# An LSTM in split fp16: half of wx_hi on GpSimd, early work reordered, and six steps of h in fp32 instead of seven

### Which function is being tuned?

```python
# x (32, 128, 512); h0 = cond_1024 (32, 512); Wx, Wh (512, 2048); b (2048); fp32
xz = einsum('ntd,dk->ntk', x, Wx) + b
def step((h, c), xz_t):
    z = xz_t + h @ Wh
    ai, af, ao, ag = split(z, 4, axis=1)
    i, f, o, g = sigmoid(ai), sigmoid(af), sigmoid(ao), tanh(ag)
    c = f * c + i * g
    h = o * tanh(c)
    return (h, c), h
# scan over the 128 steps from (h0, 0)
out = x + hs
```

### What was edited?

The h product of step 6 becomes three fp16 products (N32 = 6), while its x product stays in fp32 (NX32 = 7); ScalarE multiplies the finished fp32 tile by the common scale in between. Pieces 4 to 7 of wx_hi are made by GpSimd. In an fp16 x product x_lo by wx_hi comes ahead of x_hi by wx_lo, and wx_lo is waited for by piece. The splits of VectorE and ScalarE in the first five steps stand in another order, and the chain of scales has fewer instructions. Declarations of semaphores are left out below.

```diff
@@ -41,7 +41,8 @@
     SW = 4 * C * XB
     TW = KC // 2 * NS * H2
     AHEAD = 5
-    N32 = 7
+    N32 = 6
+    NX32 = 7
     NA = 24
     W = NS * G
     XM = 8
...
@@ -100,8 +101,10 @@
         w_scale = [scl[:, 0:1], scl[:, 1:2]]
         inv_w = [scl[:, 2:3], scl[:, 3:4]]
 
-        s_x, s_h, s_both, x_scale, h_scale, z_unscale, h_unscale, inv_x = (
-            [scl[:, 4 + 8 * r + i:5 + 8 * r + i] for r in range(2)] for i in range(8))
+        s_both, x_scale, h_scale, z_unscale, h_unscale = (
+            [scl[:, 6 + 5 * r + i:7 + 5 * r + i] for r in range(2)] for i in range(5))
+        x_and_h_scale = [scl[:, 7 + 5 * r:9 + 5 * r] for r in range(2)]
+        x_share, h_share = scl[:, 4:5], scl[:, 5:6]
 
         h0_loaded = sem("h0_loaded")
         bias_loaded = sem("bias_loaded")
...
@@ -183,7 +189,7 @@
 
         def split_count(t):
 
-            return 1 + (t - N32 + 1) // C
+            return 1 + (t - NX32 + 1) // C
 
         block = ctx.enter_context(nc.Block())
 
...
@@ -239,9 +245,11 @@
                     if i < KC:
                         product_kc(u, x_hi, w_hi[0], u * XC, i, False)
                     elif i < 2 * KC:
-                        product_kc(u, x_hi, w_lo[0], u * XC, i - KC, False)
+                        product_kc(u, x_lo, w_hi[0], u * XC, i - KC, False)
                     else:
-                        product_kc(u, x_lo, w_hi[0], u * XC, i - 2 * KC, False)
+                        if t == NX32:
+                            pe.wait_ge(w_lo_ready[0], NP // KC * (i - 2 * KC + 1))
+                        product_kc(u, x_hi, w_lo[0], u * XC, i - 2 * KC, False)
 
             def h_part(t, u, k):
 
...
@@ -324,7 +332,7 @@
                     product_kc(t, x_all, w32[0], t * XC, kc, False)
 
             pe.wait_ge(h0_loaded, 16)
-            done = XU * N32
+            done = XU * NX32
             for t in range(LOOP0 * U):
                 if t == 0:
                     for kc in range(KC):
...
@@ -342,14 +350,18 @@
                     if t == N32:
                         pe.wait_ge(w_hi_ready[1], NP)
                         pe.wait_ge(w_lo_ready[1], NP)
+                    if t < NX32:
+                        pe.wait_ge(rescaled, t - N32 + 1)
                     h_part(t, t % U, t // C - Q0 + 1 if t >= TS and t % C == 1 else None)
-                if t + AHEAD < N32:
+                if t + AHEAD < NX32:
                     pe.wait_ge(seeded, t + AHEAD + 1)
-                    product((t + AHEAD) % U, x_all, w32[0], (t + AHEAD) * XC, False)
-                else:
-                    if t + AHEAD == N32:
-                        pe.wait_ge(w_hi_ready[0], NP)
-                        pe.wait_ge(w_lo_ready[0], NP)
+                    mm = product((t + AHEAD) % U, x_all, w32[0], (t + AHEAD) * XC, False)
+                    if t + AHEAD >= N32:
+                        mm.then_inc(x_whole, 1)
+                else:
+                    if t + AHEAD == NX32:
+                        pe.wait_ge(wx_hi_rest, NP // 2)
+                        pe.wait_ge(w_hi_ready[0], NP // 2)
 
                     for i in range(XU if t < LAG else XU - 1 if t < TS - 4 else XU // 3):
                         if done < XU * min(TS, t + AHEAD + 1):
...
@@ -449,6 +461,18 @@
                 nc.scalar.activation(x_hi[:, t % U * XC:(t % U + n) * XC], x_all[:, t * XC:(t + n) * XC], ACT.Copy,
                                      scale=x_scale[r]).then_inc(xs_hi, 1)
 
+            def wh_half(first, end):
+                for p in range(first, end):
+                    s = slice(p * PIECE, (p + 1) * PIECE)
+                    nc.scalar.activation(w_hi[1][:, s], w32[1][:, s], ACT.Copy,
+                                         scale=w_scale[1]).then_inc(w_hi_ready[1], 1)
+
+            def rescale(i):
+
+                act.wait_ge(x_whole, i + 1)
+                u = (N32 + i) % U
+                nc.scalar.activation(z[u][:, :], z[u][:, :], ACT.Copy, scale=s_both[0]).then_inc(rescaled, 1)
+
             def t_half(i, piece):
                 s = slice(piece * TW // 2, (piece + 1) * TW // 2)
                 src = wx_block(*((0, 1), (0, 0), (1, 1), (1, 0))[i], piece)
...
@@ -486,28 +510,35 @@
                 gates(t, t % U, 1.0 if t < N32 else unscale_reg,
                       None if t + 1 < N32 else h_scale[0 if t + 1 < NA else 1])
                 act.wait_ge(o_ready, t + 1)
-                if t == 0:
-                    for n in range(NXA):
-                        x_mean(n)
+                if t == 1:
                     act.wait_ge(wh_magn_ready, KC)
-                if 1 <= t < 5:
-                    if t == 1:
-                        act.wait_ge(w_scale_ready, 2)
-                    for p in range(2 * t - 2, 2 * t):
-                        s = slice(p * PIECE, (p + 1) * PIECE)
-                        nc.scalar.activation(w_hi[1][:, s], w32[1][:, s], ACT.Copy,
-                                             scale=w_scale[1]).then_inc(w_hi_ready[1], 1)
-
-                if t + U < N32:
+                    act.wait_ge(w_scale_ready, 2)
+                    wh_half(0, 2)
+                    act.wait_ge(scales_ready, 1)
+                    x_half(NX32, 1, 0)
+                elif t >= 2 and t % C == 0 and t + U < TS:
+                    r = 0 if t + U < NA else 1
+                    act.wait_ge(scales_ready, r + 1)
+                    x_half(t + U, C, r)
+
+                if t + U < NX32:
                     seed(t % U, 1.0)
                 elif t + U < TS:
                     r = 0 if t + U < NA else 1
                     act.wait_ge(scales_ready, r + 1)
                     seed(t % U, s_both[r])
-                if t == 1:
-                    x_half(N32, 1, 0)
-                elif t >= 2 and t % C == 0 and t + U < TS:
-                    x_half(t + U, C, 0 if t + U < NA else 1)
+                if t == 0:
+                    for n in range(NXA):
+                        x_mean(n)
+                elif t == 1:
+                    wh_half(2, 3)
+                elif t == 2:
+                    wh_half(3, 5)
+                elif t == 3:
+                    wh_half(5, 8)
+                elif t == 4:
+                    for i in range(NX32 - N32):
+                        rescale(i)
                 if 5 <= t < 12:
                     for n in range(NXA + 2 * (t - 5), min(NXA + 2 * (t - 4), NX)):
                         x_mean(n)
...
@@ -581,11 +612,16 @@
                 power(n)
                 link(nc.vector.tensor_scalar(inv_w[n], pow2[:, n:n + 1], W_ROOM[n], None, ALU.mult))
                 nc.vector.reciprocal(w_scale[n], inv_w[n]).then_inc(w_scale_ready, 1)
+
+                link(nc.vector.tensor_scalar((x_share, h_share)[n], inv_w[n], (X_ROOM, 2.0 ** -15)[n], None, ALU.mult))
                 dve.wait_ge(w_scale_ready, n + 1)
 
             def split_lo(n, p):
                 s = slice(p * PIECE, (p + 1) * PIECE)
-                dve.wait_ge(w_hi_ready[n], p + 1)
+                if n == 0 and p >= NP // 2:
+                    dve.wait_ge(wx_hi_rest, p - NP // 2 + 1)
+                else:
+                    dve.wait_ge(w_hi_ready[n], p + 1)
                 nc.vector.scalar_tensor_tensor(out=w_lo[n][:, s], in0=w32[n][:, s], scalar=w_scale[n],
                                                in1=w_hi[n][:, s], op0=ALU.mult,
                                                op1=ALU.subtract).then_inc(w_lo_ready[n], 1)
...
@@ -597,13 +633,10 @@
 
             def common_scales(r):
                 power(2 + r)
-                link(nc.vector.tensor_scalar(inv_x[r], pow2[:, 2 + r:3 + r], X_ROOM, None, ALU.mult))
-                link(nc.vector.tensor_tensor(s_x[r], inv_x[r], inv_w[0], ALU.mult))
-                link(nc.vector.tensor_scalar(s_h[r], inv_w[1], 2.0 ** -15, None, ALU.mult))
-                link(nc.vector.tensor_tensor(z_unscale[r], s_x[r], s_h[r], ALU.max))
+                link(nc.vector.scalar_tensor_tensor(out=z_unscale[r], in0=pow2[:, 2 + r:3 + r], scalar=x_share,
+                                                    in1=h_share, op0=ALU.mult, op1=ALU.max))
                 link(nc.vector.reciprocal(s_both[r], z_unscale[r]))
-                link(nc.vector.tensor_tensor(x_scale[r], s_both[r], inv_w[0], ALU.mult))
-                link(nc.vector.tensor_tensor(h_scale[r], s_both[r], inv_w[1], ALU.mult))
+                link(nc.vector.tensor_scalar(x_and_h_scale[r], scl[:, 2:4], s_both[r], None, ALU.mult))
                 nc.vector.reciprocal(h_unscale[r], h_scale[r]).then_inc(scales_ready, 1)
                 dve.wait_ge(scales_ready, r + 1)
 
...
@@ -764,13 +797,11 @@
             dve.wait_ge(wx_magn_ready, KC)
             nc.vector.tensor_reduce(most[:, 0:1], w_magn[0][:, :], AX.X, ALU.max).then_inc(most_ready, 1)
             weight_scale(0)
-            for p in range(NP):
+            for p in range(NP // 2):
                 s = slice(p * PIECE, (p + 1) * PIECE)
```

(39 more changed lines are left out.)

### Where does the old version spend its time?

How to read it: one execution, slowest core, us unless ns; L and a number is a source line. 1 busy time by engine, 2 the same in 40 slices (tenths; PEclk the granted TensorE clock), 3 DMA queues, 4 the chain that set the end, 5 groups by cost and what they waited for, 6 DMA issues and landing times.

```text
span 672.0 us, 38500 instructions
## 1 busy us (share of the span) xinstructions
PE 654.9 (97%) x15736; PEld 425.7 (63%) x15736; DVE 521.3 (78%) x2449; ACT 416.0 (62%) x1464; POOL 1.9 (0%) x8
## 2 busy tenths in 40 slices
PE   7989999999999999999999999999999999999994
PEld 2323444444667777776777777777777767777762
DVE  3977787788787878778787878878787877878764
ACT  2575895775666666566666656666665656666552
POOL 0000000000000000000000000000000000000000
PEclk9999999999999999999999999999999999999999
DMA  8970000000000000000000000000000000000000
GB/s 326 414 290 10 18 10 19 18 12 18 20 12 20 16 16 8 16 16 11 12 16 16 8 16 16 15 8 16 16 8 16 16 16 8 16 16 8 18 19 17
DMA packets 13154, 26.20 MB, mean 39 GB/s; under 512 B 1456, under 2 KB 9904, under 8 KB 12080
## 3 DMA queue, kind: packets, MB, share of 16 engines
q1 hardware_dynamic: 13104, 25.50, 10.1%
HBM read 17.10 MB, written 8.39 MB: 38 GB/s over the span
## 4 chain that ended last, share of the span: by engine, by line
PE 87%; DVE 8%; DMA 2%; ACT 2%; issue 1%; SPq 0%; POOL 0%; ACTq 0%; DVEq 0%
PE z L224 53%; PE z L266 33%; DMA wx<-in_wx 2%; DVE wx_lo L589 1%; DVE c L633 1%; DVE wx_hi L769 1%; DVE wh_lo L589 1%; ACT wh_hi L498 1%; DVE ig L627 1%; DVE c L622 1%; ACT ifo L391 0%; DVE wx_magn L762 0%; DVE cT L638 0%; DVE oT L652 0%; ACT z L405 0%
## 5 line engine op out<-in xcount | busy, mean ns | idle before, releaser
L391 ACT ACTIVATE ifo<-z 128x128 f32<-128x128 f32 x256 | 71.8, 281 | 189.3 <-PE z L224 186.9
L266 PE MATMUL z<-wh,wx 128*32 128x256 f16 x4800 | 148.8, 273 | 0.0
L622 DVE TENSOR_TENSOR c<-ifo,c 128x64 f32<-128x64 f32 x256 | 57.6, 225 | 103.8 <-ACT ifo L391 103.4
L266 PEld LDWEIGHTS z<-wh,wx 128*32 128x32 f16 x4800 | 131.1, 97 | 10.7
L224 PE MATMUL z<-wh_hi,hT_hi 128*32 128x512 f16 x1936 | 126.2, 380 | 5.5 <-DVE hT_hi L675 5.5
L224 PE MATMUL z<-wh_lo,hT_hi 128*32 128x512 f16 x1936 | 125.9, 379 | 0.0
L224 PE MATMUL z<-wh_hi,hT_lo 128*32 128x512 f16 x1936 | 125.9, 379 | 0.0
L266 PE MATMUL z<-wx_hi,wx 128*32 128x256 f16 x2400 | 112.1, 273 | 0.0
L402 ACT ACTIVATE tanhcT<-cT 128x64 f32<-128x64 f32 x256 | 65.8, 257 | 39.8 <-DVE cT L638 34.7
L224 PEld LDWEIGHTS z<-wh_hi,hT_lo 128*32 128x32 f16 x1936 | 53.7, 97 | 50.7
L224 PEld LDWEIGHTS z<-wh_lo,hT_hi 128*32 128x32 f16 x1936 | 53.7, 97 | 50.7
(11 more groups left out here) (79 smaller groups left out, 790.4 us busy)
## 6 DMA issues: line engine op xcount, KB each, us to landing
out_y<-y SPq DMA_DIRECT2D x64, 128.0 KB, 1.7
x_all<-in_xT SPq DMA_DIRECT2D x15, 512.0 KB, 15.9
wx<-in_wx SPq DMA_DIRECT2D x4, 1024.0 KB, 11.6
wh<-in_wh SPq DMA_DIRECT2D x4, 1024.0 KB, 18.8
x_all<-in_xT SPq DMA_DIRECT2D x1, 320.0 KB, 3.1
bias_raw<-in_bias SPq DMA_DIRECT2D x1, 256.0 KB, 2.8
x_all<-in_xT SPq DMA_DIRECT2D x1, 192.0 KB, 21.6
hT<-in_h0T SPq DMA_DIRECT2D x1, 64.0 KB, 15.1
```

The lines of the kernel that those rows point to most:

```text
L266: mm = pe.matmul(z[u][j * B:(j + 1) * B, part * H2:(part + 1) * H2], a[:, first + i * B:first + (i + 1) * B], b(i, j), start=False, stop=True,
L391: nc.scalar.activation(ifo_if[:, :, s], z_if[:, :, s], ACT.Sigmoid, scale=unscale).then_inc(if_ready, 1)
L622: nc.vector.tensor_tensor(c[:, s], ifo[:, HS + s.start:HS + s.stop], c[:, s], ALU.mult).then_inc(fc_ready, 1)
```

### What were the times without the change?

| | |
|---|---|
| median of 3 runs | 673.38 us (672.88 to 673.88) |
| profiled execution | 673.82 us, span 672.0 us |
| TensorE busy | 654.9 us (97%) |
| VectorE busy | 521.3 us (78%) |
| ScalarE busy | 416.0 us (62%) |
| GpSimd busy | 1.9 us (0%) |
| mean granted clock of TensorE | 0.999 of full speed |
| chain that ended last, by engine | PE 87%, DVE 8%, DMA 2%, ACT 2% |

### What happened to the run time?

The edit cost 1.9% of the run time.

The changed kernel takes 684.97 us (683.71 to 687.11) where the kernel before, measured again beside it, takes 673.13 us (671.08 to 673.88). The ratio is 1.0186, with a 95% interval of 1.0164 to 1.0207: 11.8 us slower, where 4 us faster were forecast. The profiled execution took 683.71 us, span 681.9 us.

A forecast was written before the change was run, and what follows sets the result against it. TensorE was taken to bound the kernel, busy without a break from about 70 us. Closing 4.1 us of early gaps, less 1.0 of new ones, plus 0.86 from fp16 gave 4.0 us off 673.4: 669.4 us, range 668.5 to 671.3.

The forecast's parts named there:

- The step that failed: GpSimd's pieces of wx_hi: up to about 4 us a piece costs little, being wanted only from about 33 us.
- The rival: Slow GpSimd pieces, 6 us or more, delay wh's maximum, holding VectorE before cell 1: near 677 us; slower given 0.05.
- the sum: TensorE's early path: 4.1 us of gaps less 1.0 of new gaps plus 0.86 from fp16, 4.0 us off 673.4.
- The fp16 h product of step 6: On TensorE: three fp16 products of 0.86 us, 2.58 us, replace 3.44 us of fp32; 0.86 us less.
- New gaps of about 1 us: A wh_lo piece ahead of cell 2 delays it by some 0.8 us; perhaps 0.2 us more elsewhere.
- The rescale of the fp32 tile: Step 6, x product kept in fp32: one short rescale on ScalarE, done well ahead.
- That time won early comes off the end: TensorE is busy without a break from about 70 us, so a microsecond won before that shortens the kernel.
- the 1 us that the prediction allowed for this: VectorE slowed beside GpSimd would take back about 1 us.
- The 4.1 us of gaps in TensorE's work: Five early TensorE waits, 3.2 us by the records, each gap about 0.18 us longer: 4.1 us, removed by the change.

### Why was the prediction wrong?

**The main cause.** GpSimd reloads its code when it goes from the cross-partition reduction to `tensor_scalar`, and again on the way back: the traces have a pair of MODIFY_POOL_CONFIG instructions at each such change and none between two reductions, and behind each pair GpSimd stood still before its next operation. With four pieces of wx_hi (the fp16 part of the scaled Wx, 1024 columns each) between the first two reductions, GpSimd was idle 10.05 us, worked 11.32 us and was idle 6.20 us again, 27.6 us in all, so the maximum of wh was known at 47.2 us; VectorE wanted it ahead of the cell of step 1 and stood still 12.57 us, and TensorE waited 12.7 us. With the pieces back on VectorE and everything else kept the kernel took 670.32 us instead of 684.97 (0.9968 and 1.0186 of the kernel before, each beside its own measurement of it). One `tensor_scalar` of a single column between the same two reductions, put into the kernel before, made it 9.5 us slower (681.82 against 672.31). So two reloads with next to no work between them are enough to cause most of it, and the length of the pieces adds the rest: with one piece instead of four the kernel took 679.61 us.

**The step that failed.** The prediction held that up to about 4 us a piece on GpSimd would cost little, and it had no term for the way into and out of this kind of work; GpSimd would begin as soon as the scale of wx was there. The pieces took 2.83 us, within that bound, but the first began 9.3 us after the scale was ready, and the reduction behind them 6.2 us after the last had ended. In the traced kernel GpSimd did nothing but one kind of reduction, apart from four MEMSETs in the first half microsecond, and its one pair of MODIFY_POOL_CONFIG instructions, at 0.8 us, lay hidden under 20 us of waiting for data. So no row showed the price of a second kind; it was taken as zero. The Trainium skill, page "GPSIMD Engine Reference", section "2.1 Instruction dispatch", says that the first call to a freshly loaded kernel pays an instruction-memory load of about 6 us, counted from MODIFY_POOL_CONFIG on, with no instruction visible in the profile. The trace agrees in kind, and in size where the DMA engines were partly or nearly idle (6.20 and 7.19 us); it was 8.7 to 11.4 us while the loads from memory kept them full.

**The rival had the right path and the wrong price.** The way to a slower kernel that was named, the maximum of wh queued behind the pieces and VectorE held ahead of the cell of step 1, is what happened. It was tied to pieces of 6 us, put near 677 us and given 5 in 100. It missed the two reloads in GpSimd's chain of work, and that TensorE after the wait runs at half clock: the h product there took 4.89 us instead of 3.44. It also priced the wait too low by its own terms. It had wx_hi complete near 46 us; here it was complete at 40.7 us, the maximum followed at 47.2 us, and TensorE was idle for 12.9 us. A maximum near 46.4 us would have cost some 12 us by that (an estimate), where the way from 669.4 to 677 us allows 7.6.

**The clock.** TensorE idle for 12.9 us found the granted clock at half; that cost 1.45 us, a term that was not in the sum. In the profiled run the last h product also ran at half clock, 1.6 us more from the last h product but one to the end than in the first profile of before (14.24 against 12.64); the kernel with wx_hi on VectorE shows this end with and without, in two runs of one program.

**The sum closes for the profiled executions.** Between the h products of steps 0 and 7 the changed kernel takes 57.34 us, and with wx_hi on VectorE 43.96: 12.87 us of idle time (39.47 to 52.34) and 1.45 us of clock, less 0.94 us of two small gaps that the long wait hides, is 13.38 us. The whole executions with a profile differ by 12.9 us (683.71 against 670.78), the medians by 14.7 us: the profiled execution was the fastest of the changed kernel's four, and the other three, with a mean granted clock of 0.986 or 0.987 against 0.989, are 0.8 to 3.4 us longer. What the clock did in them no trace shows.

**What was right.** With the pieces on VectorE the rest of the change makes the kernel faster, by 0.3% (ratio 0.9968, 0.9957 to 0.998). The fp16 h product of step 6 takes 2.59 us (64.83 to 67.42) instead of 3.44, as foretold. New gaps of about 1 us were expected, and 0.94 were found, but the agreement is in part luck: the gap was foretold ahead of the h product of step 3, by a piece of wh_lo, and only 0.31 us stood there, behind a wh_hi piece of ScalarE (43.74 to 44.81 us) that held up the gates; 0.63 us stood ahead of the first fp16 product, where the reduction of x and the seed (the bias that ScalarE writes into the tile) end last. The rescale of the fp32 tile, 0.64 us of ScalarE, was off the path. That time won early comes off the end held: from the h product of step 7 to the end the kernel before and the one with the pieces on VectorE both took 597.2 us in their second profiles. VectorE was slowed beside GpSimd, by 1.4 us in two instructions, but TensorE did not wait for it, so the 1 us that the prediction allowed for this was not lost.

**A term that was too large as well.** The 4.1 us of gaps in TensorE's work that the new order was to close were read from one profile. A second one of the same kernel has 2.75 us, so the sum without GpSimd was rather 2.75 - 0.94 + 0.85 = 2.7 us than 4.0 (0.85 us is the gain of the fp16 step); the medians show 2.0 us.

### What carries over to other kernels?

GpSimd looked idle here and was free only for the kind of work it already did: before it gets a second kind, price both reloads, some 6 to 11 us each here, and ask what queues behind the way back. If a library function on GpSimd lies on a path that another engine waits for, let nothing of another kind stand between its calls, or leave that kind of work to the other engines. Only the second was run here (670.32 us). A reading of small gaps from one profile should be checked in a second before it becomes a term of a sum.

### What did the runs show of the hardware?

- The reload does not grow with the size of the work: 10.05 us ahead of four pieces, 11.40 ahead of one, 10.14 ahead of a single column. It was longer with the DMA engines busy: 10.14 us with them full and 7.19 us after the loads, in one execution; on the way back 8.70 and 8.79 us under the loads, 6.20 us where they ended on the way. No run changed the traffic alone, so that it is the cause is not shown.
- GpSimd took 2.83 us for a piece of 128x1024 from fp32 to fp16, VectorE 748 ns for the same.
- The two slow each other at single instructions. The first `y` (the output, x + h) of VectorE took 1.13 us beside a piece on GpSimd and 0.29 us without; the first `c` (the cell state) beside the start of the pieces took 0.78 us and not 0.22. The reductions of GpSimd took 1.31 us beside a wx_lo piece of VectorE, and 0.35 or 0.52 us in the kernel before. The Trainium skill, "GPSIMD Engine Reference", section "1. Specifications", lists SBUF interfaces shared with VectorE, with contention for instructions with two SBUF inputs; `y`, `c` and wx_lo are such, so the trace agrees for these. It does not slow every such instruction: beside the same pieces VectorE's next two-input instructions, from 30.44 us on, took their usual 0.21 to 0.23 us, and a wx_lo piece at 33.42 us took 1.27 us. None of this was large here: GpSimd's pieces lengthened VectorE's work by 1.4 us in two instructions, while it was waiting later anyway.
